# Taking out the matmuls without a reader ahead of attention in a one-core audio tower

## The diff under test

The helper `stay_warm` and its seven calls are deleted. All the waits stay where they were.

```diff
--- before.py
+++ after.py
@@ -1053,13 +1053,6 @@
                     ins = tp(ps[0:P, 4 + j, m:m + 4 * WIN], frow[:, P * i:P * i + P], ident[0:4 * WIN, 0:4 * WIN])
                 ins.then_inc(fT_mm, 1)
 
-            def stay_warm(bank, n):
-
-
-                for _ in range(n):
-                    mm(ps[:, bank, 0:4 * C], wqk_h[:, 0, :], wqk_h[:, :, :].rearrange("p n c -> p (n c)"),
-                       start=True, stop=True)
-
             def window_up(b):
 
                 j, hf = b // 2, b % 2
@@ -1080,8 +1073,6 @@
 
             def window_out(b):
                 j, hf = b // 2, b % 2
-                if b == 1:
-                    stay_warm(1, 14)
                 pe.wait_ge(awT_ev, b + 1)
                 if b == 0:
                     pe.wait_ge(xrow_in, 2 * B * 16)
@@ -1105,7 +1096,6 @@
                     pe.wait_ge(shifted, 2)
                 if b == 1:
                     pe.wait_ge(awT_ev, 3)
-                stay_warm(4 + 2 * (b % 2), (10, 0, 3, 3)[b])
                 pe.wait_ge(n1_odd if b % 2 else n1_even, b // 2 + 1)
                 for i in range(NT):
                     ins = tp(ps[:, 4 + 2 * (b % 2) + i // 3, P * (i % 3):P * (i % 3) + P],
@@ -1117,7 +1107,6 @@
                 at_least(pe, kS_l, b)
                 if b == 0:
                     pe.wait_ge(awT_ev, B)
-                    stay_warm(2, 5)
                 pe.wait_ge(hS_h, b + 1)
                 pe.wait_ge(hS_l, b + 1)
                 for n, bank, done in ((1, 2, k_mm), (0, 0, q_mm)):
@@ -1161,7 +1150,6 @@
                 project(b)
                 if b + 2 < B:
                     rows_up(b + 2)
-            stay_warm(5, 6)
             pe.wait_ge(kS_l, B)
             pe.wait_ge(q_l, B)
             pe.wait_ge(v_l, B)
@@ -1177,8 +1165,6 @@
 
             def probs_up(n):
                 i = n
-                if n == 0:
-                    stay_warm(4, 6)
                 pe.wait_ge(p_done, n + 1)
                 if n == 0:
                     pe.wait_ge(edge_set, 2)
```

## What the kernel has to compute

```python
# window attention: 9 neighbours, 742 windows per batch
key = einsum('nwsc,cu->nwsu', x_win, W_key); qry = einsum('nwc,cu->nwu', x_ctr, W_qry)
weight = softmax(einsum('nwsu,u->nws', tanh(qry[:, :, None] + key + b), v), axis=2)
h = einsum('nwsc,nws->nwc', x_win, weight)                   # (4, 742, 64)
# one-head attention with a relative bias, on a doubly normalized h
a = layernorm(layernorm(h), ln1_g, ln1_b)
q, k, v = split(a @ qkv_w + qkv_b, 3)
p = softmax(einsum('bnc,bmc->bnm', q, k) + rel_bias) * scale
h = h + layernorm(einsum('bnm,bmc->bnc', p, v) @ proj_w + proj_b, ln2_g, ln2_b)
# eight experts, top 2 by a gate, hidden size 128
y = layernorm(h); cw = top2 of softmax(y @ gate_w + gate_b)
h = h + sum_e cw[:, e] * (gelu(y @ W1[e] + b1[e]) @ W2[e] + b2[e])
```

## The kernel as it stood

| what | value |
|---|---|
| time, median of 2 runs | 297.57 us (297.36 to 297.77) |
| profiled execution | 290.69 us, span 288.9 us |
| mean granted TensorE clock | 0.897 of full |
| TensorE matmul busy | 247.7 us (86%) |
| VectorE busy | 191.3 us (66%) |
| ScalarE busy | 137.8 us (48%) |
| GpSimd busy | 76.8 us (27%) |

### One profiled run, no edit

How to read it: one execution, slowest core, us unless ns; L and a number is a source line. 1 busy time by engine, 2 the same in 40 slices (tenths; PEclk the granted TensorE clock), 3 DMA queues, 4 the chain that set the end, 5 groups by cost and what they waited for, 6 DMA issues and landing times. The chain is left out here.

```text
span 288.9 us, 4224 instructions
## 1 busy us (share of the span) xinstructions
PE 247.7 (86%) x1416; PEld 189.0 (65%) x1416; DVE 191.3 (66%) x532; ACT 137.8 (48%) x259; POOL 76.8 (27%) x96
## 2 busy tenths in 40 slices
PE   2879929999993887999999996986999799799993
PEld 1324304888892887999988986875676467567651
DVE  2577463332089576679899999777675886487452
ACT  1185813206026344765755563543446565745551
POOL 8342400004029500002738454508051310000000
PEclk9979986875559679999999999977799999999998
DMA  2250810000000000000000000000000010010011
GB/s 62 65 111 15 178 32 0 0 0 2 0 0 1 2 0 0 2 1 1 2 0 2 1 3 0 0 3 0 0 0 2 1 26 2 1 26 2 1 26 26
DMA packets 11911, 4.34 MB, mean 15 GB/s; under 512 B 10356, under 2 KB 11508, under 8 KB 11890
## 3 DMA queue, kind: packets, MB, share of 16 engines
q1 hardware_dynamic: 11890, 4.08, 6.6%
HBM read 3.32 MB, written 0.77 MB: 14 GB/s over the span
## 5 line engine op out<-in xcount | busy, mean ns | idle before, releaser
L980 ACT ACTIVATE kbuf<-ps,b1s 128x378 f32<-128x378 f32 x64 | 35.9, 574 | 41.7 <-PE ps L993 41.2
L826 DVE TENSOR_TENSOR ts<-kbuf,ps 128x378 f32<-128x378 f32 x64 | 34.4, 546 | 24.2 <-ACT kbuf L980 23.9
L946 ACT ACTIVATE pT_h<-ps 126x378 fp32r<-126x378 f32 x48 | 20.7, 484 | 26.3 <-PE ps L1187 26.3
L993 PE MATMUL ps<-hS,w_h 128*128 128x378 f32 x64 | 26.4, 413 | 2.4 <-ACT kbuf L980 2.4
L1262 PE MATMUL ps<-tl,picker 126*128 126x378 f32 x64 | 24.8, 387 | 4.2 <-DVE ts L826 4.2
L685 DVE TENSOR_TENSOR pT_l<-ps,pT_h 126x378 fp32r<-126x378 f32 x48 | 24.2, 545 | 5.9 <-ACT pT_h L946 5.6
L1201 PE MATMUL ps<-v_hl,pT_l 126*126 126x128 f32 x144 | 22.1, 286 | 5.0 <-DVE pT_l L685 4.9
L1271 PE MATMUL ps<-ts,w2s 128*64 128x378 f32 x128 | 24.0, 494 | 0.0
L938 ACT ACTIVATE xT<-sc,nmax 126x742 f32<-126x742 f32 x24 | 22.0, 917 | 3.2 <-DVE nmax L676 3.2
L1201 PEld LDWEIGHTS ps<-v_hl,pT_l 126*126 126x126 f32 x144 | 19.1, 194 | 6.6 <-DVE pT_l L685 6.2
L676 DVE CUSTOM_DVE_ANT_0 sc<-ps,hankel 126x742 f32<-126x742 f32 x24 | 22.0, 921 | 1.3 <-PE ps L993 1.3
(11 more groups left out here) (195 smaller groups left out, 538.7 us busy)
## 6 DMA issues: line engine op xcount, KB each, us to landing
xT<-in_x_columns SPq DMA_DIRECT2D x2, 375.0 KB, 3.2
hankel<-table_ext SPq DMA_DIRECT2D x1, 675.3 KB
xr<-in_x SPq DMA_DIRECT2D x4, 157.5 KB
out<-h SPq DMA_DIRECT2D x4, 157.5 KB
w1s<-in_L_ffn_W SPq DMA_DIRECT2D x2, 256.0 KB
w2s<-in_L_ffn_W SPq DMA_DIRECT2D x1, 256.0 KB
xr<-in_x SPq DMA_DIRECT2D x4, 30.0 KB
out<-h SPq DMA_DIRECT2D x4, 28.0 KB
```

The source lines that it names most:

```text
L826: nc.vector.tensor_tensor(gw[:, k % RW, :], ge[:, k % RG, :], ps[:, 2 + k % 2, 0:HALF], ALU.mult).then_inc(gw_done, 1)
L946: nc.scalar.activation(pT_h[:, i % 2, HALF * h:HALF * h + HALF], ps[0:P, 4 + h, 0:HALF], ACT.Copy).then_inc(pT_hi, 1)
L980: nc.scalar.activation(ge[:, k % RG, :], ps[:, k % 2, 0:HALF], ACT.Gelu, bias=b1s[:, k % E:k % E + 1]).then_inc(gelu_done, 1)
L993: ins = mm(o, a, b, start=start and n == 0, stop=stop and n == len(pairs) - 1)
```

## On the chip

Slower: a run takes 1.8% more time than it did.

The changed kernel took 299.03 us (median of 11 runs, 296.82 to 300.14), the kernel before 297.09 us (median of 10 runs, 290.88 to 299.18). The ratio is 1.018 with a 95% interval of 1.012 to 1.0241; it compares only runs within 1.5% of the fastest of their kernel, which leaves out two further runs of the changed kernel (302.79 and 303.92 us) and six of the ten of the kernel before, whose times scatter by 8 us, and so it comes out larger than the 0.7% between the two medians. The change made the kernel slower, by about 1 to 2%.

What follows compares the result with a forecast made beforehand. Between 56 and 115 us TensorE, a VectorE chain and TensorE's granted clock were taken to set the end in turn. Terms 1.0 - 0.1 - 1.3 + 0.4 + 0.7 + 1.7 gave +2.4 us, 300.0 us, range 296.6 to 303.3.

Steps and rivals of the forecast that it cites:

- the turn to attention: Start of attention: without the last twelve fillers the clock falls, some 3.5 us at half speed, costing 1.7 us.
- small sums elsewhere: Window output and projections, ahead of attention: +1.0 - 0.1 - 1.3 + 0.4 + 0.7 us.
- strongest way to a time that is not slower: Clock survives the gaps before attention, projections warm up as early as before; only +1.0 and -1.4 left, 297.2 us.
- other shape: Attention: the loss comes as two cold stretches, 302 us.
- Window output: Batch 1 without fillers: 11 matmuls at half clock, 6.7 us from an earlier start instead of 4.0; stage ends 1.0 us later.
- The first projection at half clock: First projection: even at half clock, done long before VectorE ends its 6.72 us normalization, so nothing shows.
- The later projections: Projections before attention: the second warms up later, +0.4 us; one of the last two may run colder, +0.7 in the mean.
- the two groups of three saved behind waits: Two groups of three fillers directly behind a wait: their deletion saves 0.8 and 0.5 us.

## Review

### Why the prediction was right in its time and its shape, and wrong in two of its terms

**The main cause.** Taking out the fillers made the kernel slower, 299.03 us against 297.09 (ratio 1.018, interval 1.012 to 1.0241), because TensorE's clock then falls to half as attention begins: 10.2 us at 1.2 GHz from 112.5 to 122.7 us of the span, where before it was at 2.4 GHz. From the first attention scores to the transposes of the third tile it takes 12.28 us instead of 8.44. With the twelve fillers (matmuls whose result nobody reads) around the first scores put back and the other 35 left out the kernel took 294.82 us against 295.81 for the kernel before (ratio 0.9991, interval 0.993 to 1.0052); with those twelve alone taken out it took 300.73 us (ratio 1.0205, interval 1.0087 to 1.0322). The mean granted clock was 0.822 to 0.859 in all 14 runs of the changed kernel and 0.862 to 0.903 in the 13 runs of the kernel before that stood beside the experiments.

**The forecast** was +2.4 us, 300.0 us, from a loss at the turn to attention and small sums elsewhere. The two profiled executions differ by 3.2 us at the third tile of attention, -0.64 up to the first scores and +3.84 behind them. Its strongest way to a time that is not slower, 297.2 us with the clock surviving the gaps before attention, did not come about. Its other shape, two cold stretches in attention and 302 us, came as one stretch three times as long as forecast.

**The turn to attention: right in place, too small in size.** The prediction said that the clock would fall when the fillers left two gaps, for which it took 1.5 us together, and that some 3.5 us at half speed, as in the recoveries seen before, would cost 1.7 us. The clock fell, but stayed down for 10.2 us, and that cost 3.84. The length of the cold stretch was the mis-sized term. The trace before had shorter and longer ones to choose from: 3.4 us twice (55.3 to 58.7, under fillers, and 103.1 to 106.5, under projections back to back), 6.8 us twice (41.6 to 48.5 and 92.8 to 99.7), and 23.9 us (62.1 to 86.0, mostly window output). The gaps were mis-sized too: 1.5 us is what TensorE was idle beside the fillers between 110 and 115 us (5.00 minus 3.48), and without them the gaps are 1.47 us and 1.26 us (the wait for ScalarE's exponentials), 2.73 together. Why the stretch at the start of attention lasts 10.2 us and not 3.4 is not shown. With six fillers back in the second gap alone, between the second scores and the first transposes, the clock still fell, at 114.7 us, but was back 3.4 us later, and the loss was 0.75 us. The Trainium skill, TensorE: Matmul & The Clock Gate, section "What's actually happening", has half rate as the state at rest that activity releases, with 1.2 and 2.4 GHz as the two levels; the one-microsecond windows agree, at 0.50 or 1.00 wherever no change falls inside one. The same section puts the cost of the ramp, the warm-up from the start of matmul work, below 1% of a typical span; the stretch here is a fall in the middle of the kernel, and it alone cost 3.84 of 295.1 us, 1.3%.

**Which gap.** Both gaps were counted together in the prediction. The traces point to the one ahead of the first scores: with its six fillers alone the clock stayed full through the second gap of 1.53 us idle, and the first scores to the third tile took 8.44 us, as before. That rests on one execution with each group alone.

**Window output: right in mechanism, +1.0 forecast, +0.65 measured.** The eleven small products of batch 1 ran at half clock from 57.27 to 63.87 us, 6.60 us against 4.23 (58.98 to 63.21) behind the fillers, and started 1.71 earlier. The forecast had taken 4.0 us for the latter, but their end had already met the fall of the clock at 62.1 us.

**The first projection at half clock hides, as predicted.** It ended at 91.9 instead of 88.9 us, and VectorE's normalization of 6.72 us ended at 94.9, so nothing showed.

**The later projections: +1.1 us forecast, none measured.** The second projection was to warm up later and one of the last two to run colder. The second warmed up at about 98.8 us instead of 99.7, and the clock came back for the last two at 105.7 instead of 106.5. The clock came back under the projections without fillers; with the two groups of three saved behind waits, the stage ended 0.64 us earlier (first scores at 111.37 instead of 112.01), where the forecast had it 0.7 later. This miss of 1.3 us and that of 2.1 at the turn have opposite signs, so that the total came out closer than its terms is luck.

**The size that was measured is itself soft.** The medians differ by 1.9 us, the ratio says 1.2 to 2.4%, and the trace of the two executions gives 3.2 us (1.1%) up to the third tile. The clock moves elsewhere as well, and the time with it: in the 13 runs of the kernel before beside the experiments the fastest took 291.54 us at a mean granted clock of 0.903 and the slowest 299.43 us at 0.862. With only the fillers at the turn taken out, one execution reached the first scores at 115.30 us against 112.01, on the same instructions. The same page of the Trainium skill, TensorE: Matmul & The Clock Gate, same section, says that one kernel sees the release of the clock at different points from run to run; the two traces agree, with 10.2 us at half clock around 45 us in one and 6.8 in the other.

### What to carry to other kernels

Matmuls that only keep TensorE's clock up paid in this kernel where they filled a wait directly in front of a long stretch that TensorE bounds: six of them, 0.95 us inside the wait, kept 3.84 us in the one execution that had them alone. The 35 others kept nothing that could be measured: in the traces the window output gained 0.65 us from them, and those directly behind waits cost 1.3. To place fillers, look for the last idle gap of TensorE at full clock ahead of a stage that TensorE bounds, and fill that gap without reaching past its end. Judge them by the distance between two marks inside the stage in several traces, since the total moved by 8 us between runs of one kernel.

### What the runs showed of the hardware that was not expected

- A fall of the clock can last three times as long in one place as in another, under a TensorE that is never idle for over 1.3 us in it: 10.2 us at the start of attention in the changed kernel, 3.4 us in the same place with six matmuls of 256 columns in the second gap.
- The fall came behind the first gap (1.47 us idle directly ahead of the first scores), at a moment when TensorE was already running scores back to back, about 1.1 us after it had resumed. In the two other traces with a fall there it came 1.3 to 1.6 us after the first scores.
- An idle TensorE of 1.53 us did not lower the clock where the gap before it had been filled, and one of 1.68 us was followed by a fall. The idle time of a single gap does not tell.
- One kernel of one core took 291.54 to 299.43 us in 13 runs, and the mean granted clock fell from 0.903 in the fastest to 0.862 in the slowest. Two executions reached the same instruction, behind the same program, 3.3 us apart, with 10.2 us at half clock against 6.8 in two places.
